# A recommendation model's forward pass: one pass over four tiles of 128 samples, samples stationary, split weights resident, dots copied by diagonals

### What is the reference?

```python
x = pad(numerical, 16 columns)                    # (512, 16)
for w, bias in bottom:                            # 16 -> 512 -> 256 -> 128
    x = relu(x @ w + bias)
bottom_out = x                                    # (512, 128)
emb_out = rows of 26 tables of 12500 x 128 picked by cat_features   # (512, 26, 128)
feats = concatenate([bottom_out, emb_out])        # (512, 27, 128)
Z = einsum('bnd,bmd->bnm', feats, feats)          # all dots of a sample's 27 vectors
x = concatenate([bottom_out, the 351 dots above Z's diagonal, zeros])  # (512, 480)
for w, bias in top:                               # 480 -> 1024 -> 1024 -> 512 -> 256 -> 1
    x = x @ w + bias                              # relu after all but the last
```

### Which lines change?

The top now works on tiles of 128 samples throughout. The transposed samples are the stationary operand and 512 columns of weights move. All of the first three top layers' weights (16,384 columns) are split once into `w_hi` and `w_lo`, which stay in SBUF; they come through two staging buffers of 1,024 columns. As results now have samples on partitions, ScalarE drains each 512-column group, TensorE transposes it in four pieces, VectorE adds the bias, and ScalarE and VectorE make the next layer's two parts. The fourth layer is plain fp32, and the last one is a product and a sum along the row on VectorE. Dots are first copied from PSUM for all 27 columns at once into `dot` (two strips on ScalarE, two on VectorE per chunk), and then every two chunks into `pairs` by five ScalarE copies and four predicated VectorE copies. The ring of gathered rows shrinks from 36 to 16. Cut to its core:

```diff
-W_RING = 4
-W_AHEAD = W_RING - 1
-ROW_RING = 36
+HALF_X = 2 * CHUNK
 PIECE = 1024
+PIECES = SPLIT_COLS // PIECE
+STAGES = 2
+ROW_RING = 16
...
+def products(group):
+    kt = TOP[GROUPS[group][0]][0]
+    out = []
+    for first in range(0, kt, 4):
+        for k in range(first, first + 4):
+            out += [(k, "hi", "hi"), (k, "hi", "lo")]
+        out += [(k, "lo", "hi") for k in range(first, first + 4)]
+    return out
...
+    bottom(0, 1, 2, 3)
+    bank(0, 0)
+    bottom(4)
+    piece(0)
+    bottom(5)
+    bank(0, 1)
+    piece(1)
...
+    bottom(9, 10)
+    piece(4, 5)
+    bank(0, 4)
+    piece(6, 7)
+    bank(0, 5)
+    piece(8)
+    bank(0, 6)
+    dots(0)
+    for b in range(TILES):
...
+        early = b == 0
+        mm(0)
+        bank(b + 1, 0)
+        if early:
+            piece(9, 10)
+        mm(1, 0, 4)
+        turn(0)
+        mm(1, 4)
+        low(0)
+        bank(b + 1, 1)
+        if early:
+            piece(11)
+        mm(2, 0, 4)
+        turn(1)
+        mm(2, 4, 12)
+        low(1)
+        mm(2, 12)
...
+        mm(4, 12)
+        bank(b + 1, 5)
+        turn(4)
+        mm(5)
+        bank(b + 1, 6)
+        dots(b + 1)
...
+            for p in range(PIECES):
+                if p >= STAGES:
+                    sp.wait_ge(w_lo_ready, p - STAGES + 1)
+                sp.dma_start(staged[:, p % STAGES, :], top_w[:, p * PIECE:(p + 1) * PIECE])\
+                  .then_inc(staged_loaded[p % STAGES], 16)
...
+            def mm(b, g, first, last):
...
+                    w = (w_hi if w_part == "hi" else w_lo)[:, at:at + WIDE]
+                    op = pe.matmul(acc[:, n % 2, :], x, w, start=i == 0, stop=i == len(steps) - 1)
...
+            def turn(b, g):
...
+                for m in range(4):
+                    tr = pe.transpose(turned[:, n % 2, m, :], drained[:, a % 2, m * P:(m + 1) * P], ident[:, :])
...
-            def move_chunk(n):
-
+            def chunk(n):
                 b, c = divmod(n, CHUNKS)
+                h, x = divmod(c, 2)
+                if b > 0:
+                    act.wait_ge(b_placed, 2 * (b - 1) + h + 1)
                 act.wait_ge(chunk_done, n + 1)
-                for s in range(GROUP):
-                    src = dots[QUAD * s:QUAD * s + NF, n % 2, :, s * NF:(s + 1) * NF].rearrange("p i c -> p c i")
-                    at = b * TILE + s * QUAD + c * CHUNK
-                    for q in range(3):
-                        nc.scalar.copy(pairs[QUAD * q:QUAD * q + NF, :, at:at + CHUNK], src[:, q * KT:(q + 1) * KT, :])
...
+                for s in range(2):
+                    op = nc.scalar.copy(dot[0:NF, h, :, s, x * CHUNK:(x + 1) * CHUNK],
+                                        dots_ps[QUAD * s:QUAD * s + NF, n % 2, :, s * NF:(s + 1) * NF].rearrange("p i c -> p c i"))
+                op.then_inc(act_dot, 1)
+
+            def place(m):
...
+                for q in range(3):
+                    nc.scalar.copy(to(pairs[QUAD * q:QUAD * q + NF, :, :]), dot[0:NF, h, q * KT:(q + 1) * KT, :, :])\
+                      .then_inc(a_placed, 1)
+                nc.scalar.copy(to(pairs[QUAD * 3:QUAD * 3 + NF, 0:1, :]), dot[0:NF, h, 3 * KT:3 * KT + 1, :, :])
+                nc.scalar.copy(to(pairs[QUAD * 3:QUAD * 3 + WIN, 1:2, :]), dot[0:WIN, h, NF - 1:NF, :, :])\
+                  .then_inc(a_placed, 1)
+                act.wait_ge(b_placed, m + 1)
...
+                nc.scalar.copy(columns(0, h)(pairs_hi), to(pairs)).then_inc(pairs_hi_ready, 1)
...
+            def take(b, g):
...
+                nc.scalar.copy(drained[:, a % 2, :], acc[:, a % 2, :]).then_inc(act_taken, 1)
```

More of the change, by code:

```diff
@@ L62 @@
 BOTTOM = [(1, 4), (4, 2), (2, 1), (2, KT)]
[L63 to L66, removed]
+N_BOTTOM = sum(mt for _, mt in BOTTOM)
+BIAS_COLS = [sum(mt for _, mt in BOTTOM[:n]) for n in range(len(BOTTOM))]
+TOP = [(KT, 1024), (8, 1024), (8, 512), (4, 256)]
+WIDE = 512
+GROUPS = [(0, 0), (0, 1), (1, 0), (1, 1), (2, 0), (3, 0)]
+TOP_AT = [0, 4096, 12288]
+SPLIT_COLS = 16384
+TOP_BIAS = [N_BOTTOM, N_BOTTOM + 8, N_BOTTOM + 16]
 BANK_TABLES = 4
@@ L73 @@
 CHUNKS = TILE // (GROUP * CHUNK)
-W_RING = 4
-W_AHEAD = W_RING - 1
-ROW_RING = 36
+HALF_X = 2 * CHUNK
 PIECE = 1024
-LOADS = [(0, m, 2) for m in range(0, 8, 2)] + [(1, m, 1) for m in range(8)] + [(2, m, 1) for m in range(4)] + [(3, 0, 2)]
+PIECES = SPLIT_COLS // PIECE
+STAGES = 2
+ROW_RING = 16
 def bank_tables(bank):
     return range(bank * BANK_TABLES, min(T, (bank + 1) * BANK_TABLES))
-def order():
[L94 to L127, removed]
@@ L134 @@
-TILE_PLACES = [
[4 rows of a table removed]
[L139 to L154, removed]
+def products(group):
[6 more added lines that the diff above has]
+    return out
@@ new lines, in order, with bottom, bank, piece @@
+def order():
+    work = []
+    def bottom(*groups):
+        work.extend(("bottom", i) for i in groups)
+    def bank(b, j):
+        if b < TILES:
+            work.append(("bank", b * BANKS + j))
+    def piece(*pieces):
+        work.extend(("piece", p) for p in pieces)
+    def dots(b):
+        if b == TILES:
+            return
+        work.append(("first", b))
+        for c in range(CHUNKS):
+            work.append(("chunk", b * CHUNKS + c))
+            if c % 2:
+                work.append(("place", b * 2 + c // 2))
+    bottom(0, 1, 2, 3)
[5 more added lines that the diff above has]
+    piece(1)
+    bottom(6)
+    piece(2)
+    bank(0, 2)
+    bottom(7, 8)
+    piece(3)
+    bank(0, 3)
+    bottom(9, 10)
[7 more added lines that the diff above has]
+    for b in range(TILES):
+        def mm(g, first=0, last=None):
+            n = len(products(g))
+            last = n if last is None else last
+            work.append(("mm", b, g, first, last))
+            if last == n:
+                work.append(("take", b, g))
+        def turn(g):
+            work.append(("turn", b, g))
+        def low(g):
+            work.append(("low", b, g))
+        early = b == 0
[15 more added lines that the diff above has]
+        mm(2, 12)
+        bank(b + 1, 2)
+        if early:
+            piece(12, 13)
+        mm(3, 0, 4)
+        turn(2)
+        mm(3, 4, 12)
+        low(2)
+        bank(b + 1, 3)
+        if early:
+            piece(14, 15)
+        mm(3, 12)
+        mm(4, 0, 4)
+        turn(3)
+        mm(4, 4, 12)
+        low(3)
+        bank(b + 1, 4)
+        mm(4, 12)
[4 more added lines that the diff above has]
+        dots(b + 1)
+    return work
@@ new lines, in dlrm, with act_takes, turned_tops, split_tops @@
+def dlrm(nc, cat, dense, emb, bottom_w, top_w, top_w3, biases, bias3, last_w, last_bias, identity, b_mask, out):
+    work = order()
+    turns = [x for x in work if x[0] in ("bank", "turn")]
+    turn_at = {x: n for n, x in enumerate(turns)}
+    accs = [("bottom", i) for i in range(N_BOTTOM)] + [("take", b, g) for b in range(TILES) for g in range(len(GROUPS))]
+    acc_at = {x: n for n, x in enumerate(accs)}
+    def act_takes(n):
+        return sum(x[0] == "bottom" or x[2] < 5 for x in accs[:n])
+    def turned_tops(b, g):
+        return b * 5 + g + 1
+    def split_tops(b, g):
+        return b * 4 + g + 1
@@ L179, in dlrm @@
         pairs = sb("pairs", [P, KT, B])
[L180 to L196, removed]
+        pairs_hi = sb("pairs_hi", [P, KT, TILE], F32R)
+        pairs_lo = sb("pairs_lo", [P, KT, TILE], F32R)
+        dot = sb("dot", [P, 2, NF, GROUP, HALF_X])
+        staged = sb("staged", [P, STAGES, PIECE])
+        with nc.sbuf_tensor("w_bottom", [P, 22 * P], F32) as w_bottom, nc.sbuf_tensor("plain", [P, 2 * B], F32) as plain, \
+                nc.sbuf_tensor("wrap", [P, TILES * T], F32) as wrap, nc.sbuf_tensor("row_f", [P, TILES * T], F32) as row_f:
+            pass
+        xt_hi, xt_lo = [], []
+        for n in range(2):
+            if n == 1:
+                drained = sb("drained", [P, 2, WIDE])
+                full = sb("full", [P, WIDE])
+                xt2 = sb("xt2", [P, 4, TILE])
+            xt_hi.append(sb(f"xt{n}_hi", [P, 8, TILE], F32R))
+            xt_lo.append(sb(f"xt{n}_lo", [P, 8, TILE], F32R))
         turned = ctx.enter_context(nc.psum_tensor("turned", [P, 2, BANK_TABLES, TILE], F32))
-        dots = ctx.enter_context(nc.psum_tensor("dots", [P, 2, CHUNK, P], F32))
+        dots_ps = ctx.enter_context(nc.psum_tensor("dots_ps", [P, 2, CHUNK, P], F32))
         acc = ctx.enter_context(nc.psum_tensor("acc", [P, 2, B], F32))
@@ L206, in dlrm @@
         bottom_loaded = [sem(f"bottom{n}_loaded") for n in range(len(BOTTOM))]
-        top_loaded = [sem(f"top{n}_{m}_loaded") for n, m, _ in LOADS]
-        last_loaded, bias_last_loaded = sem("last_loaded"), sem("bias_last_loaded")
+        staged_loaded = [sem(f"staged{n}_loaded") for n in range(STAGES)]
+        w3_loaded, last_loaded = sem("w3_loaded"), sem("last_loaded")
         gathered = [sem(f"gathered{u}") for u in range(TILES * BANKS)]
@@ L225, in dlrm @@
+        a_placed, b_placed = sem("a_placed"), sem("b_placed")
```

(227 more changed lines are left out.)

265 lines of the change are left out of this document (110 added, 155 removed), and 4 rows, old and new, of the table TILE_PLACES.

### Where does the old version spend its time?

One profiled execution on the slowest core, in us unless ns is written; L12 is line 12 of the kernel. 1 busy time (PEld: TensorE's weight loads), 2 busy tenths in 40 slices (PEclk: granted clock), 3 DMA queues, 4 the chain that ended last, 5 costly groups with the idle time before them and its releaser, 6 DMA issues.

```text
span 216.6 us, 3876 instructions
## 1 busy us (share of the span) xinstructions
PE 184.0 (85%) x1324; PEld 162.7 (75%) x1324; DVE 106.1 (49%) x349; ACT 129.1 (60%) x478; POOL 99.3 (46%) x109
## 2 busy tenths in 40 slices
PE   3993996657399998759999996995878999999996
PEld 1342442656399998759999995995767999999993
DVE  3001012069720328884062859966965696556420
ACT  2313334189634349966564999767976996666532
POOL 3777777777777777777777775000000000000000
PEclk9999999799889999979999999999679999999999
DMA  4957656766655663433233342000000000000000
GB/s 105 338 151 214 152 151 154 241 149 153 148 172 175 194 165 49 55 55 51 53 57 48 49 68 45 3 0 3 2 2 3 0 0 3 0 0 3 0 0 0
DMA packets 7008, 17.40 MB, mean 80 GB/s; under 512 B 2608, under 2 KB 2864, under 8 KB 6990
## 3 DMA queue, kind: packets, MB, share of 16 engines
q0 software_dynamic: 3328, 6.82, 17.5%
q1 hardware_dynamic: 3662, 10.35, 15.4%
HBM read 17.16 MB, written 0.00 MB: 79 GB/s over the span
## 4 chain that ended last, share of the span: by engine, by line
PE 55%; ACT 22%; POOL 11%; issue 7%; DMA 3%; DVE 2%; DVEq 0%
PE acc L355 19%; ACT pairs L482 14%; POOL rows L332 11%; PE acc L376 9%; PE acc L380 9%; PE acc L377 9%; PE dots L407 6%; ACT pairs L484 4%; PE turned L392 3%; DMA rows<-emb,row_index 2%; ACT pairs L485 2%; DVE pairs L576 1%; DMA cat_i<-cat 1%; ACT feats L470 1%; ACT top_hi L454 0%
## 5 line engine op out<-in xcount | busy, mean ns | idle before, releaser
L332 POOL DMA_INDIRECT rows<-emb,row_index x104 | 98.9, 951 | 34.1 <-issue 31.1
L576 DVE COPY_PREDICATED pairs<-mask,dots 27x32 f32<-27x32 uint32 (+1 forms) x256 | 46.8, 183 | 17.7 <-ACT pairs L485 13.0
L407 PE MATMUL dots<-feats 128*123 128x108 f32 x256 | 33.6, 293 | 9.6 <-DVE pairs L576 8.9
L376 PE MATMUL acc<-top_hi,w_hi 128*128 128x256 f32 x144 | 41.5, 288 | 0.1
L377 PE MATMUL acc<-top_hi,w_lo 128*128 128x256 f32 x144 | 40.9, 284 | 0.0
L380 PE MATMUL acc<-top_lo,w_hi 128*128 128x256 f32 x144 | 40.8, 284 | 0.0
L482 ACT COPY pairs<-dots 27x32 f32<-27x32 f32 x192 | 34.0, 177 | 11.3 <-PE dots L407 8.4
L407 PEld LDWEIGHTS dots<-feats 128*123 128x123 f32 x256 | 31.8, 206 | 11.2 <-DVE pairs L576 10.1
L355 PE MATMUL acc<-plain,raw 128*128 128x128 f32 (+1 forms) x276 | 39.7, 298 | 0.0
L355 PEld LDWEIGHTS acc<-plain,raw 128*128 128x128 f32 x276 | 33.0, 192 | 4.1 <-issue 3.3
L454 ACT ACTIVATE top_hi<-acc,bias 128x256 fp32r<-128x256 f32 (+1 forms) x40 | 17.4, 434 | 31.2 <-PE acc L380 19.2
(11 more groups left out here) (33 smaller groups left out, 132.1 us busy)
## 6 DMA issues: line engine op xcount, KB each, us to landing
raw<-top_w SPq DMA_DIRECT2D x17, 512.0 KB, 4.2
rows<-emb,row_index POOLq DMA_INDIRECT x104, 3.5
raw<-bottom_w SPq DMA_DIRECT2D x2, 512.0 KB, 4.2
raw<-bottom_w SPq DMA_DIRECT2D x1, 128.0 KB, 3.7
ident<-identity SPq DMA_DIRECT2D x1, 64.0 KB, 4.5
cat_i<-cat SPq DMA_DIRECT2D x1, 52.0 KB, 1.8
mask<-b_mask SPq DMA_DIRECT2D x1, 52.0 KB, 5.3
raw<-bottom_w SPq DMA_DIRECT2D x1, 32.0 KB, 1.8
```

The source lines that it names most:

```text
L332: pool.indirect_dma_start(rows[:, c % ROW_RING, :], None, emb, bass.IndirectOffsetOnAxis(ap=row_index[:, c:c + 1], axis=0),).then_inc(gath ...
L376: pe.matmul(acc[:, i % 2, 0:HALF], wh, hi, start=k == 0, stop=False)
L407: mm = pe.matmul(dots[0:DOT_ROWS, n % 2, x, 0:GROUP * NF], feats[:, i, :, :].rearrange("p s f -> p (s f)")[:, 0:DOT_ROWS], feats[:, i, :, ...
L576: last = nc.vector.copy_predicated(pairs[QUAD * q:QUAD * q + NF, 0:w, at:at + CHUNK], mask[QUAD * q:QUAD * q + NF, q * KT:q * KT + w, :], ...
```

### How long did it take before?

| | |
|---|---|
| median of 3 runs | 221.41 us (217.62 to 225.14) |
| profiled execution: its own time / its span | 218.36 us / 216.6 us |
| PE busy | 184.0 us (85%) |
| PE weight loads busy | 162.7 us (75%) |
| ScalarE (ACT) busy | 129.1 us (60%) |
| VectorE (DVE) busy | 106.1 us (49%) |
| GpSimd (POOL) busy | 99.3 us (46%) |
| granted TensorE clock, mean | 0.961 of full speed |
| HBM read | 17.16 MB |

### What was expected?

It took TensorE to bound the kernel: 46 us to the dots, 135 of TensorE work, 20 idle in the dots, 12 at layers, 6 for pieces and 4 tail made 223 us, 224 with what a run adds; range 210 to 238.

### Faster or slower?

The edit cost 20.3% of the run time.

| | before | after |
|---|---|---|
| median of 10 runs | 222.0 us (217.6 to 225.1) | 266.1 us (261.8 to 275.4) |
| ratio, 95% interval | 1 | 1.203 (1.192 to 1.214) |
| profiled execution: its time / span | 218.36 / 216.6 us | 263.39 / 261.6 us |
| TensorE busy | 184.0 us (85%) | 190.8 us (73%) |
| ScalarE / VectorE busy | 129.1 / 106.1 us | 89.4 / 92.2 us |

What follows compares the result with a forecast made beforehand.

Steps and rivals of the forecast that it cites:

- the sum: Whole kernel: 46 + TensorE's 135 + 20 idle in dots + 12 at layers + 6 for pieces + 4 tail = 223 us.
- TensorE's own work: Top layers on TensorE: split products 84 us, fourth layer about 7, transposes 9; 100 us against 105 before.
- The dots: Each tile's dots: a few large copies of 0.5 us replace small ones, so about 12 us, 5 less than now.
- The start: Before tile 0's dots: nine weight pieces ahead in ScalarE's order, two staging buffers; dots start at about 46 us, 6 later.
- Weights inside tile 0: Tile 0's top: weight pieces 9 to 15 hold it back by about 6 us.
- The layer ends: Each tile's last layers: bare latency of drain, turn, bias and relu, 3 us a tile, 12 us in the sum.
- 3 us of bare latency: Each tile's last layers: drain, turn, bias and relu take 3 us a tile, 12 us in the sum.
- The tail: The kernel's end: about 4 us.
- slower by over 2%: Whole kernel: outcome given chance 0.42, beside 0.25 for within 2% and 0.33 for faster by over 2%.

### Why was the prediction wrong?

The forecast was 224 us (210 to 238), slower by a little; it came to 266 us, slower by 20%. The direction held and the size did not. The main cause of the outcome: the change takes no time from TensorE, which bounds the kernel (an estimated 105 us of top work at full clock before and after), and lays bare waits that other work or a better-shaped transfer had hidden; TensorE's idle time rose from 33 to 71 us. The step that failed is the sum's account of TensorE between its products: it put the lower clock behind a wait at nothing (about 12 us), the wait ahead of each next tile's dots at nothing (5.5 us of idle time), and the tail at 4 us (11.3 measured). With three of these waits taken away together (four stores of 4-byte pieces made one store of rows, weights loaded six pieces ahead and not two, each tile's last two layers laid beside the next tile's dots) the kernel took 234.2 us and not 266.1. With TensorE also kept busy by unused matmuls ahead of each tile, so that its clock stayed up, it took 225.8 us, beside 219.6 us for the kernel before.

Point by point, in the profiled spans (forecast 223 us, measured 261.6 us):

- **TensorE's own work, right.** The forecast said about 100 us for the top in place of 105. Measured about 105: a product of 512 columns is issued every 0.229 us, and 0.22 had been scaled from 0.12 us for 256 columns. The page "TensorE: Matmul & The Clock Gate" of the Trainium skill (Part 1) gives 215.7 ns start to start for 512 columns; this trace has 13 ns more, in a kernel that loads a stationary operand ahead of every product. Miss: 5 us. The 105 us for the old top came out right by luck: the forecast read 0.22 us for a plain product of 128 columns from a row of 16 records in 3.55 us, two records to a product, and that row says 0.44. Its stretch had a granted clock of 0.55; behind it, at 1.00, 164 records took 18.04 us, 0.22 us for two. So the old kernel's own row held the price of the lower clock, and it was read past.
- **The dots, right.** Forecast 12 us a tile, measured 13.9, 13.4, 11.8 and 11.8; the first two ran partly at the low clock. Miss: 3 us.
- **The start, nearly right.** First dots forecast at 46 us, measured 48.8. Miss: 3 us.
- **Weights inside tile 0, mis-sized.** Forecast 6 us; tile 0's top took 47.6 us where the next two took 36.4 on average, so 11 us. Each load was only asked for once VectorE had split the piece two before it, and those pieces stood in ScalarE's order behind the first results. Loading six ahead, with nothing else changed, brought the first dot 4.1 us and tile 0's end another 6.4 us forward. Miss: 5 us.
- **The layer ends, the largest miss and a step that failed.** "3 us of bare latency" for each tile was the drain, turn, bias and relu ahead of the fourth layer; in tile 2 these left TensorE idle for 1.8 us, so that part was priced high. The inner turns hid behind products, with no wait in tiles 1 and 2. The sum left out two things. One is that TensorE waits again between the fourth layer and the next dots (2.1 us go by in tile 2, 1.7 of them idle), as VectorE does the last layer's steps first. The other, and the larger, is that the clock falls: behind 4.7 us of waiting for dots, the first 12 products took 4.6 to 5.1 us in tiles 0 to 2 and not 2.75, and the fourth layer 3.2 to 3.5 us and not 2.0. That is the lower of TensorE's two levels, 1.2 GHz and not 2.4, and the sum was written wholly in full-clock durations. It doesn't follow every wait: in tile 3 the fourth layer took 1.98 us, behind 1.5 us of idle time. At these two places the lower clock cost about 12 us over the four tiles. Filling the wait with unused matmuls alone made the kernel 8.8 us faster in the span (254.0 us median), and laying each tile's last two layers beside the next tile's dots alone made it 252.7 us. The steady tiles' tops held about 7.4 us above their 29 us of TensorE work. Over the four tiles the forecast had 12 us here, and about 26 were measured. Miss: 14 us.
- **The tail, a step that failed.** "About 4 us" took the old store's 1.6 us for granted, when the diff showed that the output now leaves as a column: 4 bytes from each of 128 partitions. It took 9.8 us, and 11.3 with VectorE's last steps. With the output stored as four rows of 512 bytes, and nothing else changed, the kernel took 257.6 us, 8 us less. The page "DMA: Bandwidth & Descriptors" of the Trainium skill (Specifications) asks for at least 512 bytes per piece for the full rate; here the span ended 1.5 us after a store of four pieces of 512 bytes was issued, and 9.8 us after one of 128 pieces of 4 bytes, which agrees in direction; whether the size of the pieces or their number does it, no run shows. Miss: 7 us.

These misses add up to 37 of the 38.6 us. None of them alone is the error; all point the same way. The direction was partly luck: "slower by over 2%" had a chance of 0.42, and the sum lay 3 us above the 221 us of the kernel before, far less than the terms that it lacked. The sum counted a wait only where it had been looked for, and took every duration at full clock.

What stays open: the 5.6 us by which the first dot still comes later than before in the fastest version. Its trace points to GpSimd and the DMA: tile 0's last gather was issued at 37.8 us and landed 6.4 us later, where before it was issued at 35.1 and landed after 4.0. Whether the ring of 16 gathered rows in place of 36 or the loads of weights beside them slow the gathers was not tried.

### What carries over to other kernels?

Once a change makes a tile one chain (product, drain, transpose, bias, relu, next product), write each tile's links down with what TensorE has to do beside each of them, and place the next tile's independent work there: the same instructions in another order were 5% faster. Price every wait of some us twice, once for itself and once for the products behind it at the granted clock that the trace shows after such waits. Read a changed output's access pattern as part of the path: a column across partitions, stored last, cost 8 us here, far more than one transposition and a copy (0.6 us).

### What did the runs show of the hardware?

Unused work can pay: 20 plain matmuls of 512 columns added to a kernel bound by TensorE made it 8.8 us faster, as the granted clock of the tops behind them rose from 0.89 and 0.91 to 1.00. And idle engines elsewhere said nothing: ScalarE lost 40 us of busy time and VectorE 14 us, while the kernel lost 44 us.
